# A graph layer, linear attention and a ternary feed-forward block on one core: how stages end and begin, and the order of the key-value sums

### Which function is being tuned?

```python
def sage_layer(h, src, dst, deg_inv, W_self, W_neigh, b):
    agg = segment_sum(h[src], dst)
    return h @ W_self + (agg * deg_inv[:, None]) @ W_neigh + b

def graph(x):
    h = relu(sage_layer(x, ..., W_self0, W_neigh0, b0))
    return sage_layer(h, ..., W_self1, W_neigh1, b1)

def mix(x):
    q, k, v = split(x @ w_qkv)                     # 16 heads of 64
    feature_map = lambda t: exp(t @ proj - max(t @ proj))   # 256 per head
    q_prime, k_prime = feature_map(q), feature_map(k)
    kv = einsum('bhtf,bhtd->bhfd', k_prime, v)
    z = 1.0 / (einsum('bhtf,bhf->bht', q_prime, k_prime.sum(2)) + 1e-6)
    return einsum('bhtf,bhfd,bht->bhtd', q_prime, kv, z) @ w_out + b_out

xn = layernorm(x)
x = x + graph(xn) + mix(xn)
x = x + ffn(layernorm(x))       # weights to -1, 0, 1; depthwise conv; silu
```

### What was edited?

It has three parts. First, a stage's semaphores are no longer cleared between two meetings of all engines: the engines meet once, at the end of the block, and GpSimd clears the semaphores at the beginning of the next stage. Second, work at the stage ends is moved: the last store of the values goes from GpSimd to SP; the first key weights of the attention are loaded and split in the first graph layer and stay where they are; in the last panel of that layer each tile's low part follows its relu, and its high part is stored before the low part is ready; the attention no longer waits for its last stores, and the five adjacency loads go from the attention's last pair to the beginning of the second graph layer. Buffers of the attention are laid out in another order for that. Third, the key-value sum of a tile waits for the features' high part alone and for the low part only before its last two products, and in the steps over k the odd tile's sum comes after the rest of the step's projection.

```diff
     def close(self):
-        if self.sems:
-            self.nc.clear_and_free_semaphores(self.sems)
-            self.nc.all_engine_barrier()
+        self.clear()                # the tail alone; other stages:
+        self.nc.all_engine_barrier()
 # nodes
+            sp.wait_ge(v_kept, UNITS)
+            sp.dma_start(v_dram[tile(t), at], v_kept_at[...]).then_inc(v_last_out, 16)
-            for u in range(UNITS):
+            for u in range(UNITS - 1):
 # first graph layer
-                if f == NF_PAN - 1:
-                    sp.wait_ge(f_seen, 2 * f + 2)
-                    sp.dma_start(next_raw[:, :, :], panel(w_next, 0)).then_inc(next_in, 16)
+                if f == NF_PAN - 2:
+                    sp.wait_ge(p_done, NCH * NT)
+                    sp.dma_start(next_raw, panel(w_next, 0)).then_inc(next_in, 16)
                 for t in range(CT):
+                    sp.wait_ge(h_hi_ready, f * CT + t + 1)
+                    sp.dma_start(hT_hi_dram[...], h_hi[...]).then_inc(h_out[t], 16)
                     sp.wait_ge(h_ready, f * CT + t + 1)
-                    sp.dma_start(hT_hi_dram[...], h_hi[...]).then_inc(h_out[t], 16)
                     sp.dma_start(hT_lo_dram[...], h_lo[...]).then_inc(h_out[t], 16)
+        def _(pool):
+            before.clear()
+                if f == NF_PAN - 1:
+                    act.wait_ge(next_in, 16)
+                    nc.scalar.copy(next_hi, next_raw).then_inc(next_hi_ready, 1)
+                if f == NF_PAN - 1:
+                    dve.wait_ge(next_hi_ready, 1)
+                    nc.vector.tensor_tensor(next_lo, next_raw, next_hi.bitcast(F32), ALU.subtract)
+                    for t in range(CT):
+                        before_relu(f, t)
+                        low_part(f, t)
 # attention
-            sp.wait_ge(att_out, 32 * HP * STEPS + 32)
+            before.clear()
-                    pool.wait_ge(z_done, HP * 2 * NT)
-                    pool.wait_ge(kv_added, HP * NT + 2)
-                    pool.wait_ge(g_done["q"], HP * CT)
-                    for i in range(PAIRS):
-                        spread_dma(pool, adj[:, i, :, :].bitcast(F32), adj_dram[...], adj_in[i])
-            for n, there, what in (("k", k_first_in, k_first), ("q", raw_in["q"], raw["q"])):
-                act.wait_ge(there, 16)
-                nc.scalar.copy(w_hi[n][:, :, :], what[:, :, :]).then_inc(w_hi_ready[n], 1)
+            act.wait_ge(raw_in["q"], 16)
+            nc.scalar.copy(w_hi["q"][:, :, :], raw["q"][:, :, :]).then_inc(w_hi_ready["q"], 1)
             def add_kv(hp, t):
-                pe.wait_ge(k_ready, hp * NT + (t + 3))
-                for h in range(2):
-                    at = slice(h * NF, (h + 1) * NF)
-                    for n, (l, r) in enumerate(((v_hi, k_hi), (v_lo, k_hi), (v_hi, k_lo))):
+                pe.wait_ge((k_even_ready, k_odd_ready)[t % 2], hp * STEPS + (t // 2 + 1))
+                for n, (l, r) in enumerate(((v_hi, k_hi), (v_lo, k_hi), (v_hi, k_lo))):
+                    if n == 2:
+                        pe.wait_ge(k_ready, hp * NT + (t + 3))
+                    for h in range(2):
                         ...
                         add_kv(hp, 2 * s - 2)
+                    some("q", hp, s, False)
+                    if s:
                         add_kv(hp, 2 * s - 1)
-                    some("q", hp, s, False)
 # second graph layer
+            pool.wait_ge(att_out, 32 * HP * STEPS + 32)
+            for i in range(PAIRS):
+                if i == BIAS_AFTER:
+                    pool.wait_ge(bias_in, 32)
+                    nc.gpsimd.tensor_tensor(bias[:, :], bias[:, :], bias2[:, :], ALU.add).then_inc(bias_ready, 1)
+                spread_dma(pool, adj[:, i, :, :].bitcast(F32), adj_dram[...], adj_in[i])
+            before.clear()
```

More of the change, by code:

```diff
@@ L85, in __init__, with clear @@
         self.nc, self.stack, self.tag, self.sems = nc, stack, tag, []
-        stack.callback(self.close)
+    def clear(self):
+        self.nc.clear_and_free_semaphores(self.sems)
     def close(self):
-        if self.sems:
-            self.nc.clear_and_free_semaphores(self.sems)
-            self.nc.all_engine_barrier()
+        self.clear()
+        self.nc.all_engine_barrier()
     def psum(self, name, shape, dt=F32):
@@ L216, in stage_nodes @@
         v_out = [m.sem(f"v_out{i}") for i in range(2)]
+        v_last_out = m.sem("v_last_out")
         dst_in = m.sem("dst_in")
@@ L294, in _ @@
             sp.wait_ge(src_in, 16)
+            t, at, _ = unit(UNITS - 1)
+            sp.wait_ge(v_kept, UNITS)
+            sp.dma_start(v_dram[tile(t), at], v_kept_at[0:M, (UNITS - 1) % 2, 0:at.stop - at.start]).then_inc(v_last_out, 16)
         @block.gpsimd
@@ L721, in _, with stage_sage0 @@
                         pe.sem_inc(all_done, 1)
-        return m.hand_over(v_out)
-def stage_sage0(nc, space, w_neigh, w_self, bias, ffn_w1T, ffn_w2T, xT_hi, xT_lo, adj, adj_dram, wide, inv_col,
+        return m, m.hand_over([*v_out, v_last_out])
+def stage_sage0(nc, space, before, w_neigh, w_self, bias, ffn_w1T, ffn_w2T, xT_hi, xT_lo, adj, adj_dram, wide, inv_col,
                 ident, ones_r, unit_w, hT_hi_dram, hT_lo_dram, w1T_dram, w2T_dram, w_next):
@@ L744, in stage_sage0 @@
         raw_f = space.sb("raw_f", [P, D], F32)
-        next_raw = space.over("next_raw", "raw_f", [P, KC, P], F32)
+        next_hi, next_lo, next_raw = (t[:, :, PW:PW + P] for t in wide)
         tern = space.sb("tern", [P, D], BF16)
@@ L776, in stage_sage0 @@
         next_in = m.sem("next_in")
+        next_hi_ready = m.sem("next_hi_ready")
         f_in = m.sem("f_in")
@@ L829, in _ @@
                     load_ws(f + 2)
-                if f == NF_PAN - 1:
-                    sp.wait_ge(f_seen, 2 * f + 2)
-                    sp.dma_start(next_raw[:, :, :], panel(w_next, 0)).then_inc(next_in, 16)
+                if f == NF_PAN - 2:
+                    sp.wait_ge(p_done, NCH * NT)
+                    sp.dma_start(next_raw, panel(w_next, 0)).then_inc(next_in, 16)
                 for t in range(CT):
+                    sp.wait_ge(h_hi_ready, f * CT + t + 1)
+                    sp.dma_start(hT_hi_dram[f * P:(f + 1) * P, cols(t)], h_hi[:, t, 0:WIDTH[t]].bitcast(F32)).then_inc(h_out[t], 16)
                     sp.wait_ge(h_ready, f * CT + t + 1)
-                    sp.dma_start(hT_hi_dram[f * P:(f + 1) * P, cols(t)], h_hi[:, t, 0:WIDTH[t]].bitcast(F32)).then_inc(h_out[t], 16)
                     sp.dma_start(hT_lo_dram[f * P:(f + 1) * P, cols(t)], h_lo[:, t, 0:WIDTH[t]].bitcast(F32)).then_inc(h_out[t], 16)
@@ L838, in _ @@
             sp.wait_ge(tern_out, 16 * 8)
+        @block.gpsimd
+        def _(pool):
+            before.clear()
         @block.scalar
@@ L916, in step, with before_relu, low_part @@
                 nc.vector.reciprocal(scale[:, :], unit_w[:, :]).then_inc(scale_ready, 1)
+            def before_relu(f, t):
+                n = f * CT + t
+                wide_t = slice(0, WIDTH[t])
+                dve.wait_ge(agg_done, n + 1)
+                if n >= 2:
+                    dve.wait_ge(pre_ready, n - 1)
+                nc.vector.tensor_tensor(mean[:, n % 2, wide_t], ps_n[t][:, wide_t], inv_row[:, cols(t)],
+                                        ALU.mult).then_inc(mean_ready, 1)
+                dve.wait_ge(mean_ready, n + 1)
+                if f:
+                    dve.wait_ge(h_out[t], 32 * f)
+                nc.vector.scalar_tensor_tensor(pre[:, t, wide_t], ps_s[t][:, wide_t], b_col[:, f:f + 1],
+                                               mean[:, n % 2, wide_t], ALU.add, ALU.add).then_inc(pre_ready, 1)
+            def low_part(f, t):
+                n = f * CT + t
+                wide_t = slice(0, WIDTH[t])
+                dve.wait_ge(h_hi_ready, n + 1)
+                nc.vector.scalar_tensor_tensor(h_lo[:, t, wide_t], pre[:, t, wide_t], 0.0, h_hi[:, t, wide_t].bitcast(F32),
+                                               ALU.max, ALU.subtract).then_inc(h_ready, 1)
             split_ws(0)
@@ L939, in _ @@
                     clip(2 * f - 7)
[L940 to L958, removed]
+                if f == NF_PAN - 1:
[4 more added lines that the diff above has]
+                        low_part(f, t)
+                else:
+                    for t in range(CT):
+                        before_relu(f, t)
+                    for t in range(CT):
+                        low_part(f, t)
                 if f + 2 < NF_PAN:
@@ L1032, in _ @@
                     turn_degrees()
-        return m.hand_over(h_out), m.hand_over([next_in])[0], next_raw
+        return m, m.hand_over(h_out), (next_hi, next_lo)
 HEADS, HD, NF = 16, 64, 256
@@ L1042, with stage_attention @@
 FILL = 6
-def stage_attention(nc, space, w_qkv, proj, xT_hi, xT_lo, ident, v_dram, oT_hi_dram, oT_lo_dram,
-                    hT_hi_dram, hT_lo_dram, next_raw, w_next, wn_hi, wn_lo, p_parts, v_out, h_out, k_first_in, k_first, adj,
-                    adj_dram):
```

(84 more changed lines are left out.)

1 line of the change is left out of this document (removed).

### Where does the old version spend its time?

One profiled execution on the slowest core, in us unless ns is written; L12 is line 12 of the kernel. 1 busy time (PEld: TensorE's weight loads), 2 busy tenths in 40 slices (PEclk: granted clock), 3 DMA queues, 4 the chain that ended last, 5 costly groups with the idle time before them and its releaser, 6 DMA issues. The chain is left out here.

```text
span 1523.9 us, 25315 instructions
## 1 busy us (share of the span) xinstructions
PE 1429.2 (94%) x9802; PEld 1351.8 (89%) x9802; DVE 741.9 (49%) x1513; ACT 604.0 (40%) x1333; POOL 310.6 (20%) x350
## 2 busy tenths in 40 slices
PE   6999899999999899999999999679999999889986
PEld 5799899999998799999999998669999999767764
DVE  7678133131413365765765765422222313367677
ACT  3388212121322366666666766411111111224434
POOL 2011000000000337447447446310000000000012
PEclk9999999999999899999999999889999999999999
DMA  9231623231412602202202205951211213653313
GB/s 234 44 98 35 203 70 110 70 109 63 137 49 94 160 8 79 65 28 79 65 28 80 65 15 177 282 154 49 64 56 52 67 55 88 172 155 81 104 46 95
DMA packets 138848, 140.39 MB, mean 92 GB/s; under 512 B 41188, under 2 KB 125970, under 8 KB 138364
## 3 DMA queue, kind: packets, MB, share of 16 engines
q1 hardware_dynamic: 133577, 119.80, 26.9%
q0 software_dynamic: 5168, 19.19, 4.6%
HBM read 94.77 MB, written 44.19 MB: 91 GB/s over the span
## 5 line engine op out<-in xcount | busy, mean ns | idle before, releaser
L1282 ACT ACTIVATE att_feat<-att_ps_z,att_neg_max 125x256 f32<-125x256 f32 x320 | 132.0, 479 | 117.2 <-DVE att_neg_max L1404 67.2
L1404 DVE TENSOR_REDUCE att_neg_max<-att_ps_z 125x2 f32<-125x512 f32 x160 | 103.2, 682 | 57.3 <-PE att_ps_z L1527 56.6
L1225 POOL TENSOR_TENSOR att_k_lo<-att_feat,att_k_hi 125x512 fp32r<-125x512 f32 x80 | 107.9, 1370 | 3.2
L141 PE MATMUL sage_ps_p<-graph_wide_hi,turned_hi 128*125 128x256 f32 x320 | 91.2, 285 | 6.2 <-PEq L92 4.8
L1852 PE MATMUL sage_ps_a<-late_p,late_adj 125*125 125x256 f32 x400 | 96.5, 281 | 0.0
L1854 PE MATMUL sage_ps_a<-late_p,late_adj 125*125 125x256 f32 x400 | 96.4, 281 | 0.0
L1766 ACT ACTIVATE sage_mean<-sage_ps_a,all_inv_col 125x256 f32<-125x256 f32 x40 | 19.0, 474 | 182.0 <-PE sage_ps_a L1854 182.0
L142 PE MATMUL sage_ps_p<-graph_wide_lo,turned_hi 128*125 128x256 f32 x320 | 91.0, 284 | 0.0
L141 PE MATMUL sage_ps_s<-late_ws_hi,turned_hi 128*125 128x256 f32 x320 | 89.9, 281 | 1.1 <-DVE late_ws_lo L1788 1.1
L143 PE MATMUL sage_ps_p<-graph_wide_hi,turned_lo 128*125 128x256 f32 x320 | 90.9, 284 | 0.0
L142 PE MATMUL sage_ps_s<-late_ws_lo,turned_hi 128*125 128x256 f32 x320 | 89.8, 281 | 0.0
(11 more groups left out here) (322 smaller groups left out, 4536.3 us busy)
## 6 DMA issues: line engine op xcount, KB each, us to landing
sage_raw_f<-in_L_ffn_w SPq DMA_DIRECT2D x16, 512.0 KB, 3.9
adj_dram<-graph_adj SPq DMA_DIRECT2D x1, 5468.8 KB
late_adj<-adj_dram POOLq DMA_DIRECT2D x5, 1093.8 KB, 10.1
att_raw_v<-v SPq DMA_DIRECT2D x8, 625.0 KB
oT_hi<-att_att_hi SPq DMA_DIRECT2D x40, 125.0 KB, 1.7
oT_lo<-att_att_lo SPq DMA_DIRECT2D x40, 125.0 KB, 1.9
sage_x_in<-in_x SPq DMA_DIRECT2D x40, 125.0 KB
mid<-sage_mid SPq DMA_DIRECT2D x40, 125.0 KB
```

Source lines behind the costliest of these rows:

```text
L141: pe.matmul(out, lh, rh, start=first, stop=False)
L1225: nc.gpsimd.tensor_tensor(k_lo[0:M, t % 2, :], feat[0:M, t % 2, :], k_hi[0:M, t % 2, :].bitcast(F32), ALU.subtract).then_inc(k_ready, 1)
L1282: last = nc.scalar.activation(feat[0:M, t % 2, h * NF:(h + 1) * NF], ps_z[t % 2][0:M, h * NF:(h + 1) * NF], ACT.Exp, bias=neg_max[0:M, t % ...
L1404: nc.vector.tensor_reduce(neg_max[0:M, t % 2, :], ps_z[t % 2][0:M, :].rearrange("p (h f) -> p h f", h=2), AX_X, ALU.max, negate=True).then ...
```

### How long did it take before?

| what | value |
|---|---|
| time, median of 3 runs (lowest, highest) | 1526.57 us (1525.92, 1529.47) |
| profiled execution: its own time | 1526.37 us |
| profiled execution: span | 1523.9 us |
| TensorE matmuls busy | 1429.2 us (94%) |
| VectorE, ScalarE, GpSimd busy | 741.9, 604.0, 310.6 us |
| mean granted TensorE clock | 0.983 of full speed |
| DMA | 140.39 MB, 92 GB/s |

### Faster or slower?

Change in run time: -1.0%.

The changed kernel took 1511.08 us (median of 4 runs, 1507.57 to 1513.52), the kernel before 1526.24 us in the same comparison: a ratio of 0.9897, with a 95% interval of 0.9873 to 0.9921. That is 15 us less, or 12 to 19 us by the interval. The two profiled spans, 1523.9 and 1511.7 us, differ by 12.2 us only, since the profiled execution of the kernel after was the slowest of its four. The ratios and intervals here are those on record and can differ by up to 0.002 from the quotient of two medians. The work is the same: TensorE's matmuls are busy for 1430.0 us (1429.2 before) and 140.39 MB are moved.

What follows compares the result with a forecast made beforehand. TensorE, busy for 94% of the span, was taken to bound the kernel. Savings of 4.6 + 7 + 2.5 + 0.5 + 2.5, or 17 us, plus 1 us for half clock, gave 1509 us, range 1502 to 1517.

Steps and rivals of the forecast that it cites:

- The largest term: Adjacency loads moved off the attention's end: TensorE starts the second layer 8 us sooner, less 1 us for the self weights.
- All the others together: Attention start 4.6 us, gap after the nodes 2.5, gap before the tail 0.5, low-part waits 2.5, half clock 1.
- The other gaps at the stage ends: TensorE starts the attention 4.6 us sooner; the gap after the nodes loses 2.5 of 4.8 us, before the tail 0.5.
- The key-value sums: In the attention, 2.5 us saved of the 4.2 us TensorE waits for the keys' low part.
- The feared slowdown: Odd tile's sums release the odd feature buffer about 1.1 us later in 32 steps: 35 us lost, 1544 us; slower 0.03.
- The end of the attention: Without the adjacency loads and GpSimd's wait behind a slow store, TensorE starts near 1000 instead of after 1007: 8 us.
- The second graph layer: Adjacency loads start here; first block, wanted some 16 us later, should arrive in time; 1 us lost for self weights.
- Shorter stretches at half clock: Shorter gaps may also shorten the half-clock stretch that follows them on TensorE: counted as 1 us.

### Why the prediction came out right, and which of its steps did not

The prediction was 1509 us; the kernel took 1511.08. It had counted 18 us saved, and the medians differ by 15, the traces by 12.2. The total is right in part by luck. The largest term was wrong: the move of the adjacency loads was to bring 7 us and cost 2.1 (15.3 given back at the attention's end, 17.4 lost in the second graph layer). All the others together were too small by 3 us (11 forecast, 14 measured), and the end of the attention gave back twice what was counted, so the sum still fell into the range.

**The other gaps at the stage ends: right.** The prediction said that TensorE would start the attention 4.6 us sooner after the first layer, and the gap behind the nodes would lose 2.5 us, that before the tail 0.5. Measured were 4.7 (8.9 to 4.2), 4.1 (4.8 to 0.7) and 0.7 us (3.1 to 2.4). The gap behind the nodes was mis-sized: it was nearly all the last store, which GpSimd issued when the others were done. With that store put back alone the gap was 3.9 us again. At the attention's start the key weights' split had stood between the stages for 2.4 us; it now runs beneath matmuls. Before it, the stores of three tiles had been issued one behind the other, until 5.0 us after the start of the first layer's last matmul; now only the last tile's stores come behind that matmul, until 3.2 us after its start. The single meeting is in these 4.7 us too: from the end of the last store's issue the next stage's first work took 1.9 us to begin before, and takes 0.5 us after, TensorE's 1.3.

**The key-value sums: right in kind, too small.** The prediction took 2.5 us of the 4.2 us that matmuls waited for the keys' low part. The steps of the attention got 5.3 us shorter, and with this part alone on the kernel before the same stretch went from 440.6 to 435.9 us, and the kernel by 0.26% (about 4 us, 1 to 7 by the interval). With the weight loads of these sums counted beside their matmuls, 13.3 us were waited for the low part before, in 32 pieces, and 2.3 us in 4 pieces after (the two can overlap), so 4.2 us was the smaller measure. The feared slowdown, that the odd feature buffer comes free later, is there but costs little: ScalarE's waits on these sums rose from 12.1 to 32.9 us, the matmuls' waits for the features only from 5.1 to 6.1.

```profile
  POOL att_k_lo L1225: 13.3, 32
```

```profile
  POOL att_k_lo L1251: 2.3, 4
```

**The end of the attention: right in kind, too small.** The prediction gave 8 us for the gap, and 8.5 were measured (10.1 to 1.6). It had not counted that the adjacency loads also held up TensorE inside the attention: its wait for `att_den` fell from 7.1 to 2.3 us, and to 2.4 with the loads alone moved. In the kernel before the clock granted behind that wait was 0.50 (1.2 GHz) for 10 us (window: PE, PEld, DVE, ACT, POOL, then clock, DMA share, GB/s):

```profile
970.00:980.00 10.00, 8.24 (x37) 8.02 (x38) 4.60 (x4) 2.48 (x6) 0.45 (x1) 0.50 1.02 241
```

From the last projection product to the second layer the kernel gained 15.3 us, about 7 more than the gap alone.

**The second graph layer: wrong.** The step that failed was to let the adjacency loads start with this layer at almost no price: "the first adjacency block is wanted some 16 us later, so it should arrive in time", with 1 us allowed for the self weights. The block came 2.0 us late, which is small. The mistake was to ask only when the moved loads would be there, and not what would stand behind them. 6.25 MB of adjacency, 3.1 MB of weights and 1.0 MB of biases now move together in 46 us; the DMA engines are at 1.02 (0.42 before), and the loads of 125 KB that every tile needs (`x_in`) land up to 31 us after their issue, or are issued late behind a store whose own issue takes 15.16 us. TensorE waits 12.9 us for the tiles that hang on them and 2.0 us for the first block, and its granted clock is 0.91 in the first 45 us and 0.88 in the 35 us behind them. The layer lost 17.4 us. With the adjacency loads alone moved, the layer lost 17.5 us, the end of the attention gave back 17.9, and the kernel took the same time (ratio 1.0001, 0.9980 to 1.0022).

**Shorter stretches at half clock: not seen in the sum.** The prediction counted 1 us for them. The mean granted clock is 0.983 in both traces. In the second graph layer it fell from 0.99 to 0.97, which may have taken what the shorter gaps gave.

The main cause of the 15 us is therefore not the move of the adjacency loads, which is even. It is the shorter stage ends and the key-value sums: in the traces, 4.8 us from the key weights split early and the stores begun early, 3.6 from the values' last store off GpSimd and the single meeting, 4 to 5 from the key-value sums, and the rest in pieces of 1 us and less. The sums and the values' store (3.2 us of the 3.6) are each shown by a run of their own; the 4.8 us are read from the two traces alone. With 5.3 us for the sums, 4.8 and 3.6 for the two stage ends and 0.8 for the tail's, less 1.2 in the first layer and 2.1 for the loads (15.3 given back, 17.4 lost), the sum is 11.2 of the 12.2 us between the spans.

The loss in the second layer does not have to come with the move. With the next panel's weights issued two tiles later the waits for `mid` fell from 12.9 to 6.3 us (single run, 1498.8 us), with the last three adjacency loads spread out the kernel took 0.9827 of the kernel before and the waits were 10.8 us, with both 0.9825 and 8.9 us. None took the wait away. What a transfer waits for agrees with the Trainium skill, "DMA: Bandwidth & Descriptors", section "Queues, rings and completion order": each DMA engine goes round between the queues that have work, and within one queue takes descriptors in their order. By that rule the small loads lose twice, behind what stands before them in SP's queue and by sharing with GpSimd's adjacency loads, and the traces agree, tile by tile. The first two `x_in` loads are issued before the next panel's weights: with these weights later they still took 22 and 33 us (21 and 31 in the kernel after), and with the adjacency loads spread out the second was there by 1003.8 us instead of 1011.9. The third stands behind the weights: with these later it was there 42.1 us after the layer's start instead of 49.4. Why SP's issues themselves take long in the crowd is left open.

### What carries over to other kernels?

A large load that is moved off one critical stretch has to be priced by what it holds up on the stretch it lands on: add up the bytes that all queues ask for in the same stretch, and look for the small transfers issued behind them, before looking at the deadline of the load itself. At a stage end, look first for what the last engine to arrive is doing there (a store on GpSimd, a split for the next stage, stores one behind the other); these were worth 2 to 3 us each, the second meeting of the engines under 1 us. And let a sum wait for each part of its operands only where the part is used.

### What did the runs show of the hardware?

- A store issued by GpSimd just before a stage end held the next stage back by about 4 us after its issue had ended (163.9 to 167.8 us with the store put back; 4.8 us in the kernel before), although no one waited for its landing. With the same store issued by SP, the engines went on 1.2 us after its issue. How much of the 4 us is GpSimd's own way of closing a block was not measured.
- An issue on SP's queue is not free when the queue is crowded: the first `mid` store of the second layer, 125 KB, took 15.16 us to issue in the kernel after and 12.30 us with the adjacency loads alone moved. It took 0.32 us in the kernel before, 2.86 us with the last three adjacency loads spread out, and 0.29 us with the next panel's weights issued behind it.
- One meeting of all engines less, with the clearing moved off it, went with 0.7 us less in the gap before the tail (3.1 to 2.4 us) and 0.9 us less behind the nodes (4.8 to 3.9 us, with the values' store on GpSimd in both), in single traces.
- A wait that is taken away can give back more than its own length. In the kernel before, the granted clock was 0.50 (1.2 GHz) from 970 to 980 us, behind a wait of 5.4 us. With the adjacency loads alone moved it was 1.00 from 960 to 990 us; the waits from the last projection product to the second layer were 13.7 us shorter and the stretch 17.9 us.
- The clock of the same code differs from run to run. In the attention's last steps it was 0.59 from 950 to 960 us in the kernel after, 0.57 and 0.50 in two runs that differ from it in the second layer alone, and in a third such run 0.83 in one window of 10 us and 1.00 in those around it. This is part of why single spans differ by some microseconds.
